# The first cross-attention: another order of work on TensorE, and the next keys normalised before the first maximum

## What was changed

TensorE's order within a batch changes: gather and project go before the values, the turn of unit 2b and the key sums go before the mix of the batch before (in batch 0: own turn, key sums, turn of unit 0, then mix and own mix). The bank ps_y passes from key sums to gather or project to values, so the waits for it move. VectorE does norm_k before the first maximum, and combine and with_bias between pT's copy and the second maximum. pT has four buffers in place of two. GpSimd's join moves from batch 3 to batch 2.

```diff
@@ -834,7 +834,7 @@
         mx, den = sb("mx", 2, 2), sb("den", 2, BT, G)
         prob = sb("prob", 2, 2, KEYS)
         px, pl = sb("px", 2, G, BT, N), sb("pl", 2, G, BT)
-        pT, pxT = sb("pT", 2, 2, MC, P), sb("pxT", G, P)
+        pT, pxT = sb("pT", 4, 2, MC, P), sb("pxT", G, P)
         inv, maskinv, lastinv = sb("inv", BT, G), sb("maskinv", BT, G, HG), sb("lastinv", BT, G, HG)
         om, own, half, summed = sb("om", 2, BT, G, HG, HD), sb("own", BT, HG, N), sb("half", BT, 2, N), sb("summed", BT, N)
         oT, y = sb("oT", 3, BT, N), sb("y", D)
@@ -920,7 +920,7 @@
                 for c in range(MC):
                     for g in range(G):
                         mine = slice(g * GW, (g + 1) * GW)
-                        mm = pe.matmul(ps_o[mine, b, :], v[:, b, c, mine], pT[:, g // 2, g % 2, c, :],
+                        mm = pe.matmul(ps_o[mine, b, :], v[:, b, c, mine], pT[:, b % 2 * 2 + g // 2, g % 2, c, :],
                                        start=(b == 0 and c == 0), stop=False, skip_group_check=True)
                 mm.then_inc(S["mixed"].sem, 1)
 
@@ -951,17 +951,17 @@
                 pe.matmul(ps_x[:, 0:M], w("c_k"), ctxT[:, s, b, :], start=True, stop=True)\
                     .then_inc(S["k_made"].sem, 1)
 
-            def key_sums(t, s, b, spare=None):
-
+            def key_sums(t, s, b):
                 pe.wait_ge(S["k_squared"].sem, S["k_squared"].upto(t, b + 1))
-                if spare:
-                    pe.wait_ge(S[spare[0]].sem, S[spare[0]].upto(spare[1]))
                 if S["v"].given(t, b):
                     pe.wait_ge(S["v"].sem, S["v"].upto(t, b))
                 pe.matmul(ps_y[:, 0:M], same8, kraw2[:, b % 2, :], start=True, stop=True).then_inc(S["kss"].sem, 1)
 
-            def values(t, s, b):
-                pe.wait_ge(S["k_log"].sem, S["k_log"].upto(t, b + 1))
+            def values(t, s, b, spare=None):
+
+                y_free(t, b)
+                if spare:
+                    pe.wait_ge(S[spare[0]].sem, S[spare[0]].upto(spare[1]))
                 for c in range(MC):
                     mm = pe.matmul(ps_y[:, c * D:(c + 1) * D], ctxT[:, s, b, c * P:(c + 1) * P], w("c_v"),
                                    start=True, stop=True)
@@ -972,7 +972,7 @@
                     pe.wait_ge(S["k"].sem, S["k"].upto(t, b + 1))
 
             def y_free(t, b):
-                pe.wait_ge(S["v"].sem, S["v"].upto(t, b + 1))
+                pe.wait_ge(S["k_log"].sem, S["k_log"].upto(t, b + 1))
 
             def turn_x(t):
                 pe.wait_ge(S["normed"].sem, S["normed"].upto(t))
@@ -1031,8 +1031,14 @@
                         turn(t, s, 2 * b - 1)
                     elif prev:
                         turn(t - 1, n, UN - 1)
-                    if one:
-                        values(*one)
+                    if b >= 2 and prev:
+                        if one:
+                            y_free(one[0], one[2])
+                        if b == 2:
+                            gather(t - 1)
+                        else:
+                            project(t - 1)
+                        spare_y = ("o_parts", t - 1) if b == 2 else ("with_bias", t - 1)
                     if nxt:
                         x_free(one[0], one[2])
                         if b == 0:
@@ -1043,27 +1049,23 @@
                             own_sums(t + 1)
                         else:
                             own_values(t + 1, n)
-                    if b:
-                        mix(t, s, b - 1)
-                    elif prev:
-                        turn_own(t - 1, n)
+                    if one:
+                        values(*one, spare=spare_y)
                     if two:
                         keys(*two, spare=spare_x)
-                    if b == 3 and prev:
-                        if one:
-                            y_free(one[0], one[2])
-                        project(t - 1)
-                        spare_y = ("with_bias", t - 1)
-                    if b == 0 and prev:
+                    if b:
+                        turn(t, s, 2 * b)
+                        if two:
+                            key_sums(*two)
+                        mix(t, s, b - 1)
+                        continue
+                    if prev:
+                        turn_own(t - 1, n)
+                    key_sums(*two)
+                    turn(t, s, 0)
+                    if prev:
                         mix(t - 1, n, BT - 1)
                         mix_own(t - 1, n)
-                    if b == 2 and prev:
-                        y_free(one[0], one[2])
-                        gather(t - 1)
-                        spare_y = ("o_parts", t - 1)
-                    turn(t, s, 2 * b)
-                    if two:
-                        key_sums(*two, spare=spare_y)
 
             def finish():
                 t, s = TILES - 1, 1
@@ -1288,8 +1290,6 @@
                         sum_heads(t - 1)
                     if b == 3 and nxt:
                         norm_own(t + 1)
-                    if b == 3 and prev:
-                        join(t - 1)
                     if one:
                         own_keys(*one)
                     if b == 3 and nxt:
@@ -1305,6 +1305,8 @@
                         spread(t - 1, 1, lastinv, "last_scaled", "o_made", "spread_last")
                     if b == 1:
                         spread_values(t, s)
+                    if b == 2 and prev:
+                        join(t - 1)
                     keep(t, s, 2 * b + 1)
 
             def finish():
@@ -1331,9 +1333,9 @@
 
             def keep_pT(t, s, u):
                 dve.wait_ge(S["turned"].sem, S["turned"].upto(t, u + 1))
-                if S["mixed"].given(t, u // 2):
-                    dve.wait_ge(S["mixed"].sem, S["mixed"].upto(t, u // 2))
-                dve.tensor_copy(pT[:, u % 2, :, :, :], ps_t[:, :].rearrange("p (g c n) -> p g c n", g=2, c=MC))\
+                if S["mixed"].given(t, u // 2 - 1):
+                    dve.wait_ge(S["mixed"].sem, S["mixed"].upto(t, u // 2 - 1))
+                dve.tensor_copy(pT[:, u % 4, :, :, :], ps_t[:, :].rearrange("p (g c n) -> p g c n", g=2, c=MC))\
                     .then_inc(S["pT"].sem, 1)
 
             def keep_own(t):
@@ -1428,13 +1430,17 @@
                     one = ahead(t, s, b, 1, nxt)
                     if b == 1 and prev:
                         keep_own_head(t - 1)
-                    maximum(t, s, 2 * b)
                     if one:
                         norm_k(*one)
+                    maximum(t, s, 2 * b)
                     if b:
                         keep_pT(t, s, 2 * b - 1)
                     elif prev:
                         keep_pT(t - 1, n, UN - 1)
+                    if b == 2 and prev:
+                        combine(t - 1, n)
+                    if b == 3 and prev:
+                        with_bias(t - 1)
                     maximum(t, s, 2 * b + 1)
                     if b == 0 and prev:
                         keep_own(t - 1)
@@ -1442,14 +1448,10 @@
                         keep_qk(t + 1)
                     if one:
                         keep_values(*one)
-                    if b == 3 and prev:
-                        with_bias(t - 1)
                     if b == 0 and prev:
                         invert(t - 1, n)
                     if b == 1 and more:
                         moments(t + 2)
-                    if b == 2 and prev:
-                        combine(t - 1, n)
                     keep_pT(t, s, 2 * b)
                     if b == 3 and more:
                         norm_x(t + 2)
```

## What the kernel has to compute

```python
def _L0_xattn_ref(x, context, qkv_w, kv_y_w, proj_w, proj_b, q_norm_w, k_norm_w):
    ...
    q = rmsnorm(q, q_norm_w)
    kx = rmsnorm(kx, k_norm_w)
    M = context.shape[1]
    kv = (context @ kv_y_w.T).reshape(B, M, 2, H, D).transpose(2, 0, 3, 1, 4)
    ky, vy = (kv[0], kv[1])
    ky = rmsnorm(ky, k_norm_w)
    k = jnp.concatenate([kx, ky], axis=2)
    v = jnp.concatenate([vx, vy], axis=2)
    attn = jax.nn.softmax(jnp.einsum('bhnd,bhmd->bhnm', q, k) * scale, axis=-1)
    out = jnp.einsum('bhnm,bhmd->bhnd', attn, v).transpose(0, 2, 1, 3).reshape(B, N, C)
    return out @ proj_w.T + proj_b
```

## The kernel as it stood

| what | value |
|---|---|
| time before | 3394.55 us, median of 3 (3389.4 to 3397.4) |
| profiled execution | 3388.05 us, span 3386.3 us |
| whole span, busy | PE 2693.0, DVE 2143.7, ACT 1560.1, POOL 1588.0 us |
| 30 to 800 us (770 us), busy | PE 696.26, DVE 529.98, ACT 474.28, POOL 379.00 us, granted clock 1.00 |
| one tile, 399.2 to 423.6 us (24.40 us), busy | PE 22.07, DVE 16.80, ACT 15.01, POOL 11.89 us |
| batches 1, 2, 3 of that tile, and batch 0 of the next | about 5.5, 7.1, 5.5 and 6.4 us |
| DVE waits for the gather's matmuls (L1404 <- L1003) | 72.1 us in 31 times |
| ACT waits for the key sums (L1106 <- L961) | 165.8 us in 126 times |

### One profiled run, no edit

One profiled execution on the slowest core, in us unless ns is written; L12 is line 12 of the kernel. 1 busy time (PEld: TensorE's weight loads), 2 busy tenths in 40 slices (PEclk: granted clock), 3 DMA queues, 4 the chain that ended last, 5 costly groups with the idle time before them and its releaser, 6 DMA issues. The chain is left out here.

```text
span 3386.3 us, 85413 instructions
## 1 busy us (share of the span) xinstructions
PE 2693.0 (80%) x28352; PEld 2164.0 (64%) x28352; DVE 2143.7 (63%) x5953; ACT 1560.1 (46%) x4541; POOL 1588.0 (47%) x2640
## 2 busy tenths in 40 slices
PE   7999999997666049969999999999995776674990
PEld 4666666665555049957778777777784665553770
DVE  4666666665898436646776676776765555774442
ACT  4666666664555013324444344444444556662440
POOL 2545454543577730037777677777732221222007
PEclk9999999999888579979999999999997997886995
DMA  2000000000111546631111111111100000002212
GB/s 90 26 19 25 19 25 19 23 21 2 38 52 49 201 121 174 171 104 34 37 35 29 35 35 30 35 35 30 34 7 1 1 1 8 18 17 107 59 50 74
DMA packets 158458, 159.71 MB, mean 47 GB/s; under 512 B 23456, under 2 KB 137376, under 8 KB 157472
## 3 DMA queue, kind: packets, MB, share of 16 engines
q1 hardware_dynamic: 80432, 70.74, 7.3%
q0 software_dynamic: 20480, 41.98, 4.3%
q10 hardware_dynamic: 57328, 44.19, 4.0%
HBM read 103.35 MB, written 53.48 MB: 46 GB/s over the span
## 5 line engine op out<-in xcount | busy, mean ns | idle before, releaser
L1934 POOL DMA_INDIRECT y_picked<-f_ys,idy x256 | 246.3, 962 | 308.0 <-POOLq L98 265.9
L1801 ACT ACTIVATE y_prob<-y_ps_s,y_mx 128x514 f32<-128x514 f32 x256 | 176.5, 690 | 452.1 <-DVE y_mx L2009 452.1
L2309 POOL DMA_INDIRECT f_xs<-acc,f_idx x256 | 264.2, 1032 | 130.7 <-issue 80.7
L1094 ACT ACTIVATE x_prob<-x_ps_s,x_mx 128x289 f32<-128x289 f32 x512 | 252.4, 498 | 125.1 <-DVE x_mx L1329 124.1
L1615 PEld LDWEIGHTS y_ps_o<-y_v,y_pT 128*128 128x128 f32 x2048 | 250.3, 192 | 59.9 <-issue 42.3
L1615 PE MATMUL y_ps_o<-y_v,y_pT 128*128 128x64 f32 x2048 | 273.6, 277 | 10.9 <-DVE y_om L2102 9.6
L1329 DVE TENSOR_REDUCE x_mx<-x_ps_s 128x2 f32<-128x578 f32 x256 | 193.0, 754 | 80.6 <-PE x_ps_s L896 80.5
L1336 DVE COPY x_pT<-x_ps_t 128x512 f32<-128x512 f32 x256 | 175.8, 687 | 67.2 <-PE x_ps_t L910 62.7
L2009 DVE TENSOR_REDUCE y_mx<-y_ps_s 128x1 f32<-128x514 f32 x256 | 176.0, 688 | 65.9 <-PE y_ps_s L1587 64.0
L1809 ACT ACTIVATE y_pT<-y_ps_t 128x512 f32<-128x512 f32 x256 | 152.8, 597 | 139.0 <-PE y_ps_t L1601 138.8
L1884 POOL TENSOR_TENSOR y_ka<-y_ka,y_ka_sin 128x257 f32<-128x257 f32 x128 | 139.3, 1088 | 129.8 <-DVE y_ka_sin L2019 129.8
(11 more groups left out here) (492 smaller groups left out, 8317.9 us busy)
## 6 DMA issues: line engine op xcount, KB each, us to landing
fe_xg<-f_xs SPq DMA_DIRECT2D x320, 64.0 KB, 2.2
f_ys<-fe_yk ACTq DMA_DIRECT2D x160, 128.0 KB, 2.4
x_ctxT<-ctx_dram SPq DMA_DIRECT2D x32, 514.0 KB, 3.5
y_ctxT<-ctx_dram SPq DMA_DIRECT2D x32, 514.0 KB, 3.6
f_weights<-w_one_dram ACTq DMA_DIRECT2D x1, 10240.0 KB, 29.4
ge_xg<-g_xs SPq DMA_DIRECT2D x72, 64.0 KB, 1.8
g_ys<-ge_yk ACTq DMA_DIRECT2D x72, 64.0 KB, 1.5
f_xs<-acc,f_idx POOLq DMA_INDIRECT x256
```

The costliest lines, as they stand in the source:

```text
L1094: ins = act.activation(prob[:, p, g, :], ps_s[:, gg, 0:KEYS], ACT.Exp, bias=mx[:, p, g:g + 1], accum_out=den[:, s, b, gg:gg + 1])
L1801: ins = act.activation(prob[:, p, :, :], ps_s[:, 2 * p:2 * p + 2, 0:M], ACT.Exp, bias=mx[:, p:p + 1], accum_out=den[:, s, b, p:p + 1])
L1934: pool.indirect_dma_start(out=picked[:, t % 2, k * D:(k + 1) * D], out_offset=None, in_=ys, in_offset=bass.IndirectOffsetOnAxis(ap=idy[:, ...
L2309: pool.indirect_dma_start(out=self.xs, out_offset=bass.IndirectOffsetOnAxis(ap=self.idx[:, t, k:k + 1], axis=0), in_=self.normed[:, t, :], ...
```

## Timing with the edit

Run time went up by 2.7%.

The changed kernel takes 3483.18 us (median of 4, 3478.2 to 3513.76) against 3395.98 us for the kernel before: ratio 1.0274, interval 1.0222 to 1.0327. It is slower by 87 us; the forecast of 3420 us was 24 us above the kernel before, and 3450 us was the upper end of the range. The profiled execution is the 3513.76 us one, the highest of the four; its span of 3512.0 us is 125.7 us over that of before.

What follows compares the result with a forecast made beforehand. The prediction took a loop over three engines, with no engine full, to bound the first cross-attention. Batch changes summed to +0.9 us a tile, +28 us over 32 tiles: 3420 us, 8 times in 10 between 3372 and 3450.

Steps and rivals of the forecast that it cites:

- the loop over scores, two maxima, exponentials, square and key sums: First cross-attention: a loop over three engines ties batches; no engine is full, TensorE busy 22.1 of 24.4 us a tile.
- Direction, slower: Whole kernel: slower by over 0.2% given chance 0.63, within 0.2% 0.10, faster by over 0.2% 0.27.
- the sum: The batch changes of a first cross-attention tile added up: +0.9 us a tile, 32 tiles, +28 us.
- norm_k ahead of the maximum gains 0.2 to 0.3 us a batch: VectorE: 0.48 us of normalisation leaves between the maxima; first maximum at about 1.07 instead of 0.9 us; loop gains 0.2 to 0.3.
- Batch 0 from 6.36 to 6.95 us: Key sums at 4.47 us after the scores, next scores 0.5 + 1.98 us later, behind mix, own mix and turn.
- Batches 1 and 3, +0.25 us each: Mix behind the key sums costs 0.47 us, less the loop's gain: 5.7 against 5.5 us.
- its own words, that nothing is gained there: Batch 1: the own-head product stands ahead of both, so moving the normalisation gains nothing.
- Batch 2, 7.1 to 6.9 us: Gather comes forward into idle time but holds the second maximum until about 3.75 us; 6.9 against 7.1 us.
- The strongest way to the other side, 3362 us: Key sums find their square ready; waits for normalised keys and pT (0.25 to 0.4 us a batch) vanish, saving 1 us a tile.

## Review

### Why the prediction was wrong in size, and where it was right

**The main cause.** The changed kernel is 87 us slower chiefly because batch 0 of each tile (of four batches) became one chain over TensorE, VectorE and ScalarE. TensorE's new order put the own turn, the transposition of the finished tile's probabilities for its own rows of x, behind the matmul that makes the next keys. The keys overwrite the bank ps_x, so they wait for the copy of xT, which ScalarE does behind two exponentials; with the own turn so late, VectorE's copies of pxT and of the values come late, and the key sums wait for the latter to free the bank ps_y. In one batch 0 of the trace the scores started at 329.32 us and the key sums at 334.84, 5.52 us later and 1.15 us after their square was ready. With the own turn alone put back ahead of the keys, batch 0 fell from 8.0 to 6.96 us and the kernel from 3483.2 to 3437.2 us. With the whole old order of TensorE in batch 0 it took 3427.0 us: 56 of the 87 us went with that order.

**The other 31 us** have two causes that hide one another: the mix (probabilities times values) behind the key sums, and norm_k (the normalisation of the next keys) ahead of the first maximum. On top of the old batch 0, mixes put back early changed nothing (3429.4 us); with norm_k also back behind the maximum the kernel took 3397.2 us. In the changed kernel norm_k alone put back changed nothing (3480.6 us), yet in the kernel before, norm_k alone put first cost 49 us (3441.6 against 3392.1 us). The reason is in the timelines: norm_k follows the key sums by log and root whatever lies between. If the mix lies between key sums and scores, the root ends about 0.5 us after the scores start; without it, it ends at 1.0 to 1.1 us, and in batch 3 the first maximum then starts 1.77 us after the scores instead of 0.83. One of the four combinations, mixes late and norm_k behind the maximum with the old batch 0, was not run; there norm_k first may already cost something, as batch 1 rose from 5.92 to 6.28 us when the key sums of batch 0 came directly ahead of its scores. That norm_k first costs nothing while the mixes are late was seen only beside the changed batch 0, where batches 1 and 3 took 6.02 and 6.19 us with norm_k put back and 5.92 and 6.06 us without.

Point by point:

- *That the loop over scores, two maxima, exponentials, square and key sums sets the time, and TensorE's own work does not:* right in batches 1 and 3. There the key sums of the kernel before began 0.04 and 0.05 us after their square ended (medians over the tiles). In batches 0 and 2 they began 1.10 and 1.88 us after it, behind other steps of TensorE: in the batch 0 that starts at 417.37 us the square ends at 422.09, the turn starts at 422.71, and the key sums start at 423.20:

```profile
423.20 0.60 PE L961 MATMUL x_ps_y<-x_k,consts 128*128 128x257 f32 x2
```

  In the changed kernel TensorE was busy 624.8 us of the 770 from 30 to 800 us, against 696.3 us before.

- *Direction, slower:* right, and for a reason that is a part of the cause: with the own turn put back ahead of the keys, so without the chain that was missed, the kernel was still 43 us slower than before (3437.2 against 3394.6 us), where the sum said 28 us.
- *That norm_k ahead of the maximum gains 0.2 to 0.3 us a batch:* in batch 0 the square did end 0.32 us earlier than with norm_k put back (4.41 against 4.73 us after the scores), but in the changed kernel the key sums waited for the values' copy and nothing came of it. In batches 1 and 3 the square ended 0.08 and 0.05 us earlier. That the same place costs 49 us in the kernel before, where the mix stays early, was not foreseen.
- *Batch 0 from 6.36 to 6.95 us:* this is the step that failed. The sum let the key sums wait for the square alone. It left out that the keys wait for the copy of xT and that the key sums wait for the copy of the values, behind the copy of pxT. Measured: 8.0 us at full clock, with the key sums 5.52 us after the scores where the sum had 4.47. With the own turn put back ahead of the keys the sum holds in its parts, too: key sums at 4.47 us, batch 0 in 6.96 us.
- *Batches 1 and 3, +0.25 us each:* mis-sized. Measured +0.55 and +0.68 us in the profiled run (5.48 to 6.03, 5.39 to 6.07), and 5.92 and 6.06 us with the own turn put back, where the clock stayed full. The sum took 0.47 us for the mix, from its start to that of the own mix; to that of the scores, which follow it here, it is 0.58 us. Against that the sum set a gain of about 0.25 us. Measured, the key sums came 0.12 us earlier in batch 1 and 0.14 us later in batch 3, where with_bias now stands ahead of the second maximum (medians). For batch 1 the sum also went against its own words, that nothing is gained there: the mix alone would have made it +0.47 us.
- *Batch 2, 7.1 to 6.9 us:* right, 6.83 on average, 6.90 in most tiles; the second maximum started at 3.51 us, where 3.75 was assumed.
- *The strongest way to the other side, 3362 us, with the square ready when the key sums come:* no run came out faster. In batches 1 to 3 of the changed kernel the key sums began 0.04 to 0.06 us after the square. In batch 0 they found it ready, but because they were held by the copy of the values. With the own turn ahead, the key sums' weight loads waited 75.4 us for the square.
- *Not in the prediction: the clock.* It explains why the profiled run shows 9.4 to 10.3 us in most batches 0: at 8.0 us each they would sum to 36 us less, and this run took 31 us more than the median. The other runs lie at 3478 to 3484 us. An estimate from the batch times at full clock (8.0, 5.92, 6.83, 6.06 us) gives 82 us over the profiled run of the kernel before, so about 3470 us; whether falls of the clock make up the rest is not shown, as these runs were not profiled. Their mean granted clock over the whole kernel was 0.908 to 0.911, against 0.899 in the profiled run.

The Trainium skill, TensorE: Matmul & The Clock Gate, section "The mechanism", has matmuls as strictly in order at start and end. The trace agrees for the starts: the own turn started at 333.04 us, 3.72 us after the scores, only behind keys that were held until 332.50. Put ahead of the keys it started 2.44 us after the scores (338.86 to 341.30 us).

### What to carry to other kernels

When one step is moved past another on an in-order engine, list for each step that it passes what that step waits for, and for each buffer that it shares who must empty it and behind what that one stands; the sum that failed here had the right work behind the key sums and lacked a copy two engines away. A step put first "because its input is ready anyway" must be checked against the new distance to the producer of that input. And where two parts of a change are undone singly and nothing moves, undo them together before calling either harmless.

### What the runs showed of the hardware

TensorE's granted clock fell within this stage in the profiled run of the changed kernel: from 30 to 800 us it was 0.94 on average, against 1.00 in the kernel before. Busy time in stretches (us, busy by engine and count, granted clock, DMA share, GB/s), first the changed kernel, then the changed kernel with norm_k put back:

```profile
100.00:400.00 300.00, 240.95 (x2464) 172.95 (x2464) 186.88 (x383) 162.41 (x550) 132.51 (x349) 0.98 0.07 20
500.00:800.00 300.00, 244.29 (x2327) 175.31 (x2327) 175.84 (x359) 151.37 (x512) 124.94 (x329) 0.91 0.06 18
```

```profile
500.00:800.00 300.00, 243.80 (x2480) 171.61 (x2479) 189.54 (x389) 165.82 (x553) 135.22 (x355) 1.00 0.07 19
```

A mean of 0.91 is a mix of the two levels, 2.4 and 1.2 GHz. In a batch 0 where it fell, TensorE had stood idle 1.31 us ahead of the keys and 1.21 us ahead of the key sums, and what followed took 1.7 times as long:

```profile
415.95 0.70 PE L951 MATMUL x_ps_x<-x_ctxT,W 128*128 128x257 f32 x2 [1.31 <-ACT x_xT L1122]
...
418.29 0.67 PE L958 MATMUL x_ps_y<-x_k,consts 128*128 128x257 f32 x2 [1.21 <-DVE x_v L1358]
...
420.60 1.86 PE L939 MATMUL x_ps_o<-x_pxT,x_vx 128*32 128x128 f32 x32
```

The own mix took 1.86 us instead of 1.06, and the turn 1.01 instead of 0.60. But the batch 0 from 329.32 to 337.33 us of the same run had idle stretches of 1.26 and 1.21 us at the same places and kept its clock. So did the whole stage in the kernel with norm_k put back (1.00 from 30 to 800 us), whose batch 0 is as long and has as little TensorE work, with 0.86 us idle ahead of the turn of x, 0.19 ahead of the keys and 1.21 ahead of the key sums. And two kernels with more TensorE work had short falls: the kernel before with norm_k first (busy 256.35 of the 300 us from 500 us on, clock 0.98) and the one with all mixes early and norm_k first (263.75 us, 0.99). So what decides is left open. What a fall costs is shown: batch 0 at mostly 9.66 to 10.2 instead of 8.0 us.

The Trainium skill, TensorE: Matmul & The Clock Gate, section "What's actually happening", has the throttled state as the default, which activity releases. The falls behind stretches of idleness agree with it; the batches 0 that kept their clock show that idle stretches of this size do not always bring one.
